# An attention and expert block on one core: the head of the program dealt out anew between the engines

**Profile.** How to read it: one execution, slowest core, us unless ns; L and a number is a source line. 1 busy time by engine, 2 the same in 40 slices (tenths; PEclk the granted TensorE clock), 3 DMA queues, 4 the chain that set the end, 5 groups by cost and what they waited for, 6 DMA issues and landing times.

```text
span 807.4 us, 12745 instructions
## 1 busy us (share of the span) xinstructions
PE 777.2 (96%) x4764; PEld 311.8 (39%) x4802; DVE 659.5 (82%) x772; ACT 607.8 (75%) x1202; POOL 138.1 (17%) x257
## 2 busy tenths in 40 slices
PE   7999999999999999999999999999999999999986
PEld 3553333333333333334433333334433333333443
DVE  7779889888888898897788889896788889798236
ACT  6538888888888787786688788786688878888752
POOL 5561112000001112013011112004011111104012
PEclk9999999999999999999999999999999999999997
DMA  9533400000002000020001000020001000010010
GB/s 346 225 102 107 133 21 20 21 21 20 20 20 57 14 17 19 20 73 20 20 25 54 21 20 21 20 73 21 12 23 50 28 14 14 14 45 35 12 61 13
DMA packets 16994, 37.78 MB, mean 47 GB/s; under 512 B 3486, under 2 KB 3870, under 8 KB 15774
## 3 DMA queue, kind: packets, MB, share of 16 engines
q1 hardware_dynamic: 16502, 35.85, 13.3%
q10 hardware_dynamic: 432, 1.13, 0.4%
HBM read 23.47 MB, written 13.62 MB: 46 GB/s over the span
## 4 chain that ended last, share of the span: by engine, by line
PE 83%; DVE 8%; ACT 6%; issue 1%; DMA 1%; POOL 0%; DVEq 0%; ACTq 0%; POOLq 0%
PE XB L668 29%; PE EB L641 28%; PE MB L624 15%; DVE TOPS L1206 5%; ACT PR L1015 3%; PE EB L708 2%; ACT QS L974 2%; PE EB L651 2%; PE EB L506 1%; PE MB L721 1%; PE EB L653 1%; PE XB L554 1%; ACT PR L912 1%; PE EB L605 1%; DMA XG<-x 1%
## 5 line engine op out<-in xcount | busy, mean ns | idle before, releaser
L1206 DVE TENSOR_REDUCE TOPS<-MB 128x2 f32<-128x1024 f32 x512 | 606.1, 1220 | 105.3 <-PE MB L624 104.0
L1015 ACT ACTIVATE PR<-EB 128x512 f32<-128x512 f32 x1024 | 535.1, 602 | 99.2 <-PE EB L641 96.3
L668 PE MATMUL XB<-PR,VV 128*16 128x512 f32 x2048 | 269.2, 597 | 0.7 <-ACT PR L1015 0.7
L641 PE MATMUL EB<-QS,KR 36*128 36x512 f32 x768 | 235.5, 477 | 7.8 <-ACT PR L1015 7.0
L641 PEld LDWEIGHTS EB<-QS,KR 36*128 36x128 f32 x768 | 100.3, 183 | 189.2 <-ACT PR L1015 179.7
L624 PE MATMUL MB<-KR,QP 33*128 33x512 f32 x768 | 141.5, 429 | 2.4 <-DVE TOPS L1206 1.8
L1443 POOL TENSOR_TENSOR SHIFT<-NEGMAX,ZERO 128x8 bf16<-128x8 f32 x32 | 7.4, 232 | 581.3 <-DVE NEGMAX L1213 581.3
L624 PEld LDWEIGHTS MB<-KR,QP 33*128 33x128 f32 x768 | 72.6, 185 | 49.7 <-DVE TOPS L1206 47.6
L641 PE MATMUL EB<-QS,K 36*128 36x512 f32 x256 | 79.0, 474 | 2.1 <-ACT PR L1015 2.1
L641 PEld LDWEIGHTS EB<-QS,K 36*128 36x128 f32 x256 | 34.8, 184 | 65.3 <-ACT PR L1015 63.8
L668 PEld LDWEIGHTS XB<-PR,VV 128*16 128x16 f32 x2048 | 33.4, 94 | 63.6 <-ACT PR L1015 42.2
(11 more groups left out here) (187 smaller groups left out, 376.7 us busy)
## 6 DMA issues: line engine op xcount, KB each, us to landing
attn_sums<-AS SPq DMA_DIRECT2D x31, 256.0 KB
QP<-q_parts SPq DMA_DIRECT2D x124, 32.0 KB
KR<-k_parts SPq DMA_DIRECT2D x24, 128.0 KB
MBC<-masks SPq DMA_DIRECT2D x3, 1024.0 KB, 4.8
EARLY<-rope SPq DMA_DIRECT2D x4, 512.0 KB, 9.1
EARLY<-w_up SPq DMA_DIRECT2D x1, 2048.0 KB, 13.8
EARLY<-w_down SPq DMA_DIRECT2D x1, 2048.0 KB, 18.3
k_parts<-PART SPq DMA_DIRECT2D x4, 512.0 KB, 3.3
```

The source lines that it names most:

```text
L641: nc.tensor.matmul(bank, keys(v % NP)[at, tile * P:(tile + 1) * P], QS[at, v % 2, :], start=True, stop=True).then_inc(ring_full, 1)
L668: mm = nc.tensor.matmul(XB[32 * j:32 * j + VW, :], VV[:, q, 2 * s + e, col:col + VW], PR[:, s % 2, j, :], start=(s == 0), stop=(s == STEPS ...
L1015: nc.scalar.activation(PR[:, s % 2, j, :], bank, ACT.Exp, scale=SCALE).then_inc(ring_taken, 1)
L1206: nc.vector.tensor_reduce(TOPS[:, w % 2, :, t, n], MB[:, 2 * (f % 2):2 * (f % 2) + 2, :], AX.X, ALU.max).then_inc(max_taken, 1)
```

**Timings so far.**

| | before |
|---|---|
| time, median of 3 | 811.61 us (811.45 to 823.27) |
| profiled execution | 809.3 us, span 807.4 us |
| TensorE (PE) busy | 777.2 us, 96% |
| VectorE (DVE) busy | 659.5 us, 82% |
| ScalarE (ACT) busy | 607.8 us, 75% |
| GpSimd (POOL) busy | 138.1 us, 17% |
| chain that ended last | PE 83%, DVE 8%, ACT 6% |

**Task.**

```python
mod = (_silu(c) @ wmod)                       # six rows of 128: sa, ca, ga, sb, cb, gb
ga, gb = (sign(g) * maximum(abs(g), 0.25) for g in (ga, gb))
h = _layernorm(x) * (1 + ca) + sa             # x: 2048 rows of 128
q, k, v = (h @ W.T + b for W, b in ...)       # 16 heads of 8; q and k are then rotated (RoPE)
attn = softmax(q @ k.T / sqrt(8)) @ v
x = x + ga * (attn @ Wo.T + bo)
h = _layernorm(x) * (1 + cb) + sb
top2 = top_k(softmax(h @ gate_w.T), 2)        # 8 experts, each x @ w_up @ w_down, without an activation
x = x + gb * sum(h @ w_up[e] @ w_down[e] for e in top2)
return x
```

**Modification.** It deals the normalisation of the four chunks to ScalarE (half of chunk 0, chunks 1 and 3) and VectorE (half of chunk 0, chunk 2); ScalarE did all of it. It makes the raw gates right behind the first modulation products, in another bank, and the value bias ahead of the first values. Fills stand in pairs in the head, and the other products between the pairs; only chunk 0's values are made ahead of the fills. Experts 5, 6 and 7 are folded in the first step (6 and 7 before). GpSimd's first split stands ahead of a subtraction, ScalarE's high part of projection 5 ahead of its last pick. TensorE gets four more of the products on zeros that are there to be run only ("keep_awake").

```diff
--- before.py
+++ after.py
@@ -217,8 +217,8 @@
         T_COS, T_SIN = ([PR[:, 1, 2 * (i % 2) + n, :] for i in range(DVE_PROJ)] + [PR[:, 0, n, :]] +
                         [SPREAD[:, (2 * i + n) * CW:(2 * i + n + 1) * CW] for i in range(2)] +
                         [(WOUT, YOUT)[n][:, :, :].rearrange("p t d -> p (t d)")] for n in range(2))
-        RAW = H2T[:, 0:3 * P].rearrange("p (n d) -> p n d", n=3)
-        BV_COLS = H2T[:, 3 * P:4 * P]
+        BV_COLS = H2T[:, 0:P]
+        RAW = H2T[:, P:4 * P].rearrange("p (n d) -> p n d", n=3)
         CHOSEN = HM[:, SLOTS // 2:, :, :].rearrange("p t (k e) n -> p (t k) (e n)", k=2)
         V_EVEN, V_ODD, RECIP, NORM = range(4)
         RECX, NORMX = WOUT[:, :, :].rearrange("p t d -> p (t d)"), YOUT[:, :, :].rearrange("p t d -> p (t d)")
@@ -247,7 +247,7 @@
             sem, ("proj_mm", "rope_mul", "q_biased", "q_mul", "rope_done", "hi_done", "lo_done"))
         shift_cleared, pick_cleared, pick_made, pick_mm, pick_out, raw_out, nm_done, ones_set, bv_mm, bv_out = map(
             sem, ("shift_cleared", "pick_cleared", "pick_made", "pick_mm", "pick_out", "raw_out", "nm_done", "ones_set", "bv_mm", "bv_out"))
-        pool_rope = sem("pool_rope")
+        pool_rope, xn_act = sem("pool_rope"), sem("xn_act")
         v_mm, v_done, const_set, we_mm, we_out, we_done = map(sem, ("v_mm", "v_done", "const_set", "we_mm", "we_out", "we_done"))
         part_saved = [sem(f"part_saved{i}") for i in range(SLOTS)]
         k_loaded = [sem(f"k_loaded{p}") for p in range(NP)]
@@ -294,6 +294,10 @@
 
             return 2 * n + half + 1 if n < 2 else 4 + 2 * half + n - 2 + 1
 
+
+        NORM_ACT = (range(0, 2), range(4, 8), (), range(12, 16))
+        NORM_DVE = (range(2, 4), (), range(8, 12), ())
+
         def rotated(i):
             return (rope_done, i + 1) if i < DVE_PROJ else (pool_rope, i - DVE_PROJ + 1)
 
@@ -301,7 +305,7 @@
             return XB[:, :]
 
         def value_bank(c):
-            return (MB[:, 2, :], MB[:, 3, :], XB[:, :], XB[:, :])[c]
+            return MB[:, 3, :] if c == 0 else XB[:, :]
 
         def pick_bank(k):
             return XB[:, :] if k == 1 else EB[:, 2, :]
@@ -480,7 +484,8 @@
         def _(pe):
 
             def transpose_x(c):
-                pe.wait_ge(xn_done, TPC * (c + 1))
+                pe.wait_ge(xn_act, sum(map(len, NORM_ACT[:c + 1])))
+                pe.wait_ge(xn_done, sum(map(len, NORM_DVE[:c + 1])))
                 if c >= 2:
                     pe.wait_ge(ht_done, c - 1)
                 for t in range(TPC):
@@ -497,6 +502,8 @@
                         pe.wait_ge(ht_done, c + 1)
                     if i == 0 and n == 0:
                         pe.wait_ge(w_loaded[1], 16)
+                    if i == 1 and n == 0:
+                        pe.wait_ge(raw_out, 1)
                     if i in (2, 3, 5) and n == 0:
                         pe.wait_ge(rope_mul, {2: 2, 3: 6, 5: 8}[i])
                     if i == NCH:
@@ -510,12 +517,12 @@
             def values(c):
                 if c == 0:
                     pe.wait_ge(w_loaded[2], 16)
-                if c < 2:
-                    pe.wait_ge(rope_mul, 3 + c)
-                elif c == 2:
+                if c == 0:
+                    pe.wait_ge(rope_mul, 4)
+                elif c == 1:
                     pe.wait_ge(q_biased, 2)
                 else:
-                    pe.wait_ge(v_done, NCH - 1)
+                    pe.wait_ge(v_done, c)
                 bank = value_bank(c)
                 for t in range(TPC):
                     mm = nc.tensor.matmul(bank[:, t * P:(t + 1) * P], HT[:, c, t * P:(t + 1) * P],
@@ -527,8 +534,9 @@
                 i = SELECTED[k]
                 if k == 0:
                     pe.wait_ge(pick_made, 4)
+                    pe.wait_ge(bv_out, 1)
                 if k == 1:
-                    pe.wait_ge(bv_out, 1)
+                    pe.wait_ge(raw_out, 2)
                 if k == 2:
                     pe.wait_ge(q_biased, 1)
                 if k >= 3:
@@ -559,12 +567,20 @@
             def raw_gates():
 
                 pe.wait_ge(crep_done, 1)
-                pe.wait_ge(pick_out, len(SELECTED))
                 for n, seg in enumerate((GA, GB)):
-                    nc.tensor.matmul(EB[:, 2, n * P:(n + 1) * P], CREP[:, :], W[:, W_MOD + seg * P:W_MOD + (seg + 1) * P],
-                                     start=True, stop=True)
-                nc.tensor.matmul(EB[:, 2, 2 * P:3 * P], BV_COLS, W[:, W_O:W_O + P],
-                                 start=True, stop=True).then_inc(mod_mm, 1)
+                    mm = nc.tensor.matmul(MB[:, 2, n * P:(n + 1) * P], CREP[:, :], W[:, W_MOD + seg * P:W_MOD + (seg + 1) * P],
+                                          start=True, stop=True)
+                mm.then_inc(mod_mm, 1)
+
+            def value_bias(behind_wo):
+
+                if behind_wo:
+                    pe.wait_ge(bv_out, 1)
+                    pe.wait_ge(modc_done, 2)
+                    nc.tensor.matmul(XB[:, 0:P], BV_COLS, W[:, W_O:W_O + P], start=True, stop=True).then_inc(mod_mm, 1)
+                else:
+                    pe.wait_ge(w_loaded[2], 16)
+                    nc.tensor.transpose(EB[:, 2, 0:P], W[:, W_BV:W_BV + P], ident).then_inc(bv_mm, 1)
 
             def keep_awake(products):
 
@@ -575,26 +591,26 @@
             pe.wait_ge(shift_cleared, 1)
             keep_awake(13)
             pe.wait_ge(w_loaded[0], 16)
+            keep_awake(3)
             pe.wait_ge(silu_done, 1)
             for n, seg in enumerate((SA, CA, SB, CB)):
                 mm = nc.tensor.matmul(XB[:, n:n + 1], W[:, W_MOD + seg * P:W_MOD + (seg + 1) * P], SILU[:, 3:4],
                                       start=True, stop=True)
             mm.then_inc(modc_mm, 1)
+            raw_gates()
             keep_awake(3)
             transpose_x(0)
-            keep_awake(3)
+            keep_awake(4)
             project(0)
             transpose_x(1)
             project(1)
+            value_bias(False)
             transpose_x(2)
+            project(2)
             transpose_x(3)
-            project(2)
-            pe.wait_ge(w_loaded[2], 16)
-            pe.wait_ge(modc_done, 2)
-            nc.tensor.transpose(XB[:, 0:P], W[:, W_BV:W_BV + P], ident).then_inc(bv_mm, 1)
             pick(0)
+            value_bias(True)
             values(0)
-            values(1)
             pick(1)
             project(3, (0,))
 
@@ -610,7 +626,7 @@
                 n, t = divmod(i, TPC)
                 p = w % NP
                 if f == 1:
-                    pe.wait_ge(v_done, 2)
+                    pe.wait_ge(v_done, 1)
                 if w == 0 and t == 0:
                     pe.wait_ge(pick_out, 2 + n)
                 if w > 0 and i == 0:
@@ -754,59 +770,54 @@
                     last_experts(s)
                 elif f >= FILLS * UNITS:
                     keep_clock(bank_free(("score", v, s, 1)), 2)
-                if (v, s) == (0, 0):
-                    pe.wait_ge(raw_out, 1)
                 for j in range(1, 3):
                     score(v, s, j)
                 if (v, s) != (0, 0):
                     weigh(*step_before(v, s))
                 else:
-                    fold_expert(6)
-                    fold_expert(7)
+                    for e in range(5, NE):
+                        fold_expert(e)
 
             pe.wait_ge(ht_done, NCH)
-            fill(0)
+            for f in range(2):
+                fill(f)
             project(3, (1,))
-            fill(1)
-            project(4, (0,))
-            fill(2)
-            project(4, (1,))
-            fill(3)
+            project(4)
+            for f in range(2, 4):
+                fill(f)
             pick(2)
-            fill(4)
+            values(1)
+            for f in range(4, 6):
+                fill(f)
             values(2)
-            fill(5)
+            project(5, (0,))
+            for f in range(6, 8):
+                fill(f)
+            pick(3)
             values(3)
-            fill(6)
-            project(5, (0,))
-            fill(7)
-            pick(3)
+            for f in range(8, 10):
+                fill(f)
             project(5, (1,))
-            fill(8)
             fold_expert(0)
-            fill(9)
+            for f in range(10, 12):
+                fill(f)
+            pick(4)
+            project(6, (0,))
+            for f in range(12, 14):
+                fill(f)
+            project(6, (1,))
             fold_expert(1)
-            fill(10)
-            project(6, (0,))
-            fill(11)
-            pick(4)
-            project(6, (1,))
-            fill(12)
+            for f in range(14, 16):
+                fill(f)
+            project(7)
+            for f in range(16, 18):
+                fill(f)
             fold_expert(2)
-            fill(13)
-            project(7, (0,))
-            fill(14)
-            project(7, (1,))
-            fill(15)
-            raw_gates()
-            fill(16)
```

(64 more changed lines are left out.)

**Estimate beforehand.** TensorE's work in the head was taken to set the end: first fill 1.2 to 2.9 us earlier, stretch about 1.7 us shorter, fold +1.1, so 1.8 to 3.5 us off 811.6; forecast 808.8 us, range 806.5 to 812.0.

**Effect.** New time over old: 0.9953, so close to no change.

| | before | after |
|---|---|---|
| median | 811.84 us | 808.15 us |
| lowest of 18 | 809.09 us | 806.32 us |
| ratio after to before | | 0.9953 (95% interval 0.9937 to 0.997) |
| profiled execution | 809.3 us, span 807.4 us | 810.14 us, span 808.3 us |
| mean granted clock in it | 0.992 | 0.989 |

A forecast was written before the change was run, and what follows sets the result against it.

The forecast's parts named there:

- the fold of an expert that moved behind it: Head before the first shift: one fold leaves this stretch, saving 1.1 us, and comes back behind the shift, costing 1.1 us.
- the place of the first split on GpSimd: Before the first shift: GpSimd's split moves ahead of a subtraction (1.3 us); TensorE's wait for it was 1.9 us.
- the new wait: Before fills 12 to 15: ScalarE makes the fifth chunk's high part before copying the last pick; stall priced at 2.2 us.
- the two cases: Start of the kernel: the first fill comes 2.9 us earlier if TensorE's clock stays up, otherwise 1.2 us.
- the full-clock case: Start of the kernel: if TensorE's clock stays up, the first fill comes 2.9 us earlier.
- the value product moved behind it: Deferred from before the first fill, 0.9 us of its gain; adds 1.1 us to the stretch before the first shift.
- The pairs: Head before the first shift: pairs of fills put other products over TensorE's waits for PSUM copies, saving about 1.5 us.

**Why the prediction was right in the sum, and wrong in its parts.**

The forecast was 808.8 us (806.5 to 812.0), within 2%; 808.15 us was measured. It said that only the head before the loop changes, that TensorE's time there sets the end, and that the kernel gains 1.8 to 3.5 us. That held. The lowest times differ by 2.8 us, and the traces show that the head sets the end: from the first shift product to the end of the span it is 753.0 and 753.1 us with the old order of the head, and 753.9 to 754.1 us in four kernels with the new one, wherever the clock was full behind that product. The extra 1 us is the fold of an expert that moved behind it, priced at 1.1 us. Several parts of the sum did not hold, and that their errors offset each other was luck.

**The main cause is the place of the first split on GpSimd.** The first shift product needs the first maxima split into parts, and in the kernel before GpSimd made this split behind a subtraction, projection 6's low part, which the split does not need. With the split moved ahead of it in the kernel before, and nothing else changed, TensorE's wait fell from 1.9 to 0.3 us, the lowest time by 1.8 us, and the ratio was 0.9951 (0.9932 to 0.9971); the whole change gave 0.9953 (0.9937 to 0.997). With the split put back behind the low part in the changed kernel, the ratio was 1.0011 (0.9985 to 1.0036). So this one move is the gain, and all the rest together nets nothing that could be measured, or a small loss. The prediction's sum took 1.9 us for the move, about what it brought, but as one term among several: it left between nothing and 1.6 us for the rest.

**Left out: what that low part waits for.** In words the prediction gave the move only the 1.3 us of the subtraction; its sum took the whole wait of 1.9 us without a reason for the difference. The reason is that the subtraction starts late: in the kernel before it waited 1.35 us for a high part on ScalarE, which stood behind the bias of the last projection and a copy of the raw gates. The changed kernel with the split late again has 2.0 us there, and TensorE's wait was 2.9 us.

**Missed: the clock behind a wait.** The prediction priced each wait by its length alone, and spoke of the clock only for the start. In a run of the kernel before with three zero products added at the start, a wait of 1.9 us for the split was followed by a stretch at clock 0.55, and the products that take 6.8 us took 11.4; in the profile of the kernel before, the same wait was followed by full clock. So a wait can cost more than its length. This fits what the split's move is worth, 1.8 us between the lowest times and about 4 us by the ratio. It fits as well that the changed kernel with the split late has its lowest time 4.6 us higher for a wait of 2.9 us; in its trace the clock was 0.50 from 56 to 58 us. That the clock makes this difference in the executions without a trace is argued, not shown.

**Right in mechanism, too small in size: the new wait.** The prediction said that the fills would stand because ScalarE makes the fifth chunk's high part (in the program's count, projection 5's) before the last pick's copy, and priced it at 2.2 us. It was 3.0 us in the trace, and in the longest execution 9.73 us at half clock followed. With the copy put first again the wait was gone and the lowest time was 804.4 us against 806.3, the median 805.52 against 808.15. This wait costs 1.9 us of the lowest time, as much as the split's move alone gives (1.8 us).

In the trace the last pick's product was done by 38.91 us (38.18 and 0.73), and its copy started at 42.02 us, behind the high part. The Trainium skill, "PSUM — Partial Sum Buffer", section "Engine vs sequencer instructions", says that ScalarE's queue is strictly first in, first out. The trace agrees.

**The start: between the two cases.** The first fill was to come 2.9 us earlier at full clock and 1.2 us at half. The clock was full from 8 to 13 us and it came 1.75 us earlier, so the full-clock case was priced too high. Of the 1.75 us, 0.89 us are the value product moved behind it (TensorE's first value products took 1.95 us before and 1.06 after), which comes back later in the head. What the zeros give is not settled. Added alone to the kernel before, they brought the first fill forward by 0.63 us; but two traces with the same head and no added zeros differ by 0.84 us there, and the changed kernel without its early zeros had full clock and its first fill at 22.49 us, for 22.54 with them. The normalisation dealt to two engines was not run alone. The first fill comes at 23.66 us in the kernel before with the zeros and at 22.54 us in the changed one, both at full clock, 1.12 us apart; the value product is 0.89 of that, so little is left for the normalisation by then. The pick in front of the first fill now waits 0.8 us for GpSimd's low part.

**The pairs: 1.5 us were credited, for another reason than the one the trace shows.** Two fills in a row were to hide the copies that TensorE waited for. The copies are hidden (waits of 0.4 and 0.3 us come back when the fills stand one by one), but two maxima in a row make TensorE wait for VectorE, 1.0 us in all. What the pairs save is TensorE's own time: the same products, from the first fill to the wait for the last pick, kept it busy for 16.12 us in pairs and 17.86 us one by one, at full clock. It came to that wait 1.4 us sooner, and stood there 1.0 us longer. The lowest time with the fills one by one was 0.4 us higher.

What stays open: what the zeros are worth in the changed kernel, and what the pairs bring at the end. Without the zeros the lowest time was 0.8 us higher and the median 1.9, with single fills 0.4 and 2.0 us, but the kernel before had medians up to 1.9 us apart between the sets of runs.

**What to carry to other kernels.**

When an engine waits at a point that every later instruction stands behind, look at the releasing engine's own order first: moving a small operation ahead of one that it does not need can be worth more than regrouping a whole head, and it is one line to try alone. Follow what the operation ahead of it waits for in turn: here it waited longer (1.35 us) than it ran (1.27 us). Where a change moves several orders at once, look at each engine's order for a copy that now stands behind a longer chain, as the last pick did here, for it can give the gain back. And a regrouping may shorten the products themselves: compare the busy time of the same products, not only the waits.

**What the runs showed of the hardware.**

TensorE's clock is granted at 1.00 or 0.50 of full speed, and one and the same wait can be followed by either. After the 3.0 us wait of the changed kernel it was 0.50 for 9.73 us in one execution, with TensorE busy throughout, and without the early zeros, after the same wait, 0.65 on the mean of the 4.79 us from 42.71 us. With the fills one by one the wait was 2.0 us, and the clock 0.52 on the mean from 45 to 55 us. After a wait of 1.9 us it stayed at 1.00 in one execution of the kernel before, and was 0.55 on the mean of the next 11.41 us in one with zeros added at the start; after the waits of 1.4 us and 0.3 us in the two kernels that took the long waits away it stayed at 1.00. The changed kernel's 18 executions go with it: 806.32 us at a mean clock of 0.997, 810.14 us at 0.989.

At full clock TensorE took 16.12 us for a run of products in which two fills stood in a row, and 17.86 us for the same products with the fills one by one. Why is not shown.

The head of the program up to 20 us is the same in the kernel before and in the one with only the split moved, but the clock was back at 1.00 by 13 us in the profile of the one, and 0.50 up to 15 us in the other. The Trainium skill, "TensorE: Matmul & The Clock Gate", Part 1, lists these two states of the clock, 1.2 and 2.4 GHz, and says that how many products at the start run at the lower one varies from run to run of the same kernel. These rows agree. A difference of a few us between two traces can be this alone, so the times of many executions have to decide.
